# A transformer layer on one core: first score chunks moved into the projection phase, the barrier between the phases taken out, work for absent groups removed, last additions unordered

## The edit

The step 1 chunks of unit 0 are made in blocks 6 to 13 of phase 1, six to a block in three pairs, in the two banks that hold the transposed tokens (`bT`). Batch 0's Q and K stacks, its first V and the first expert's weights are loaded during phase 1, for which buffers are laid out in another order. The `phase` semaphore and its waits are gone, so each engine goes on by the semaphores of the data it needs. Unit 0 does its first transposition as part `P` in slot 33 and its expert parts from slot 35 on. Batch element 0 has no `W` parts, unit 31 no `T`, no step 1 and no maxima for a next unit; all 32 units have a plan of their own, with `S1` of a batch element's last unit inside the slots. The last four additions wait for the rows of `S1` of unit 31 and not for each other, and the last two have buffers of their own.

```diff
-        WO_AT = [["W0"], ["W1", "W2"], ["W3"], []]
-        USES = []  (...one list for the four groups, used for every batch element)
+        def parts_of(u):
+            b, g = u // NG, u % NG
+            first = ["P"] if u == 0 else []
+            wo = WO_AT[g] if b else []
+            nxt = ["T"] if u + 1 < U else []
+            return first + ["H0", "H1", "H2", "H3"] + wo + ["S0"] + nxt + ["S1"]
...
+        FFN0 = 35
+        def plan(u):
...
+                if u == U - 1:
+                    n1 = 0
...
+            first = FFN0 if u == 0 else 0
...
+                fill = [max(0, round(max(o, level) - w)) if slot >= first else 0
+                        for slot, (o, w) in enumerate(zip(others, own))]
...
+            if u == 0:
+                fill[FFN0 - 2] += WORK["P"]
...
+        def wo_rows(b, r):
+            if b == B - 1 and r >= 2:
+                return pt[0][:, r - 2, :].rearrange("p (t c) -> p t c", t=2)
+            return wob[r % 2][:, :, :]
+
+        EARLY = list(range(6, 14))
+        def early_chunks(n, pair):
+            return [6 * EARLY.index(n) + 2 * pair + i for i in range(2)] if n in EARLY else []
...
# SyncE
+            for n in range(NB):
+                loads(n // 2, n % 2)
+                stores(n // 2, n % 2)
+                if n == 3:
...
+                    for g in range(2):
+                        load_stack(ks[g], 1, TERMS_K, 0, g, qk_ready[g])
+                        load_stack(qs[g], 0, TERMS_Q, 0, g, qk_ready[g])
+                    sp.wait_ge(rw1_lo, 1)
+                    load_w1(0)
+                    load_v(0, 0, 0)
+                if n == NB - 2:
+                    store_max(0, 0, 0)
...
-            sp.wait_ge(phase, 5)
...
+                if u == 0:
+                    for i in range(PB):
+                        sp.wait_ge(scat[i], 16 + 128 * (NB // PB))
+                    load_disp(0, 0)
...
# GpSimd: additions of the attention's rows
+                    if u == U:
+                        add_wo(B - 1, r, add_done(ADD[(U - 1, "S1")]))
+                    else:
+                        add_wo(u // NG - 1, r, add_done(ADD[(u, k)] - 1))
...
-            for t in (attc, atth, attl):
-                o = nc.gpsimd.memset(t[:, :, :].bitcast(F32), 0.0)
...
# ScalarE: before it writes a W part's rows
-                    act.wait_ge(added, add_done(b, ADD[(r - 2, f"W{r - 2}")]) if r >= 2 else add_done(b, -1))
+                    if r < 2 or u < U:
+                        n = [i for i, (v, kk) in enumerate(ADDS) if kk in (f"W{r}", f"W{(r + 2) % 4}") and i < ADD[(u, k)]]
+                        act.wait_ge(added, add_done(n[-1]) if n else add_done(-1))
...
# VectorE, phase 1
                 if n:
                     positions(n - 1)
+                early(n, 0)
                 if n + 1 < NB:
                     for c in range(KC):
                         low(c, n + 1, (n + 1) % 2)
                 if n + 2 < NB:
                     statistics(n + 2, n % 2, n // 2 + 2)
+                early(n, 1)
                 dve.wait_ge(l_ready, n + 1)
                 nc.vector.tensor_copy(ltp[:, :], bL[:, :]).then_inc(lt_done, 1)
+                early(n, 2)
+                if n == NB - 2:
+                    late_max(0, 0)
+                    max_parts(0, 0)
                 rest(n, 0)
...
-            dve.drain().then_inc(phase, 1)
...
# TensorE, phase 1
+            def early(n, pair):
+                for i in early_chunks(n, pair):
+                    if i == 0:
+                        pe.wait_ge(qk_ready[0], 192)
+                    s1_chunk(0, i // HG, i % HG, 0, bT)
...
                     for m in range(MH):
+                        if m == 4:
+                            early(n, 0)
...
                     if n + 1 < NB:
+                        if n in EARLY:
+                            pe.wait_ge(s1_max, APART + 2 + early_chunks(n, 0)[1] + 1)
                         transposes(n + 1, (p + 1) % PB)
...
+                    if n in EARLY:
+                        pe.wait_ge(lo_done, 2 * n + 4)
+                        early(n, 1)
...
                     o.then_inc(l_ready, 1)
+                    early(n, 2)
...
-            for s in range(NS):
-                for j in range(HG):
-                    s1_chunk(0, s, j, 0)
-                if s == 5:
-                    pe.wait_ge(s1_max, APART + 2 + 16)
-                    nc.tensor.transpose(bAV[0][0:16, 0:P], mxA[0]...)
-            pe.wait_ge(phase, 5)
...
# TensorE, phase 2
+            for u in range(U):
...
+                for slot in range(NS * HG):
...
+                    s2_chunk(u, s, j, g)
+                    if u + 1 < U:
+                        s1_chunk(u + 1, s, j, g1, bS1)
+                    if u == 0 and slot == 0:
+                        places(NB - 1)
...
+                    for k, lo, hi in slices(u, slot):
+                        part(u, k, lo, hi)
-                    if g == NG - 1:
-                        part(b, g, "S1", 0, 4)
-                        av_step(u, NS - 1, g)
-                        part(b, g, "S1", 4, WORK["S"])
+            av_step(U - 1, NS - 1, NG - 1)
             for r in range(4):
...
+                part(U, f"W{r}", 0, WORK["W"])
```

More of the change, by code:

```diff
@@ L336, in layer_kernel @@
         M_AT = {"M1": 1, "M0": 25}
-        def plan(g):
-            parts = [k for gg, k, _ in USES if gg == g and not (g == NG - 1 and k == "S1")]
+        FFN0 = 35
+        def plan(u):
+            g = u % NG
+            parts = parts_of(u)
             total = sum(WORK[k[0]] for k in parts)
@@ L379, in schedule, with slices, after, unended @@
             return slots, ends
[L381 to L392, removed]
-        def att_value(b, gg, c):
-            return 4 + 4 * b + {(0, 0): 2, (0, 1): 3, (1, 0): 4, (1, 1): 5}[gg, c]
-        def later(i, p, by, of):
-            return ((p + by) % of, (PB // of) * i + (p + by) // of)
+        SCHEDULE = [schedule(u) for u in range(U)]
+        def slices(u, slot):
+            return SCHEDULE[u][0][slot]
+        def after(u, slot, kinds, lag):
+            return [k for k, z in SCHEDULE[u][1].items() if k[0] in kinds and slot == z + lag]
+        def unended(u, kinds, lag):
+            return [k for k, z in SCHEDULE[u][1].items() if k[0] in kinds and NS * HG <= z + lag]
+        def att_value(b, gg, c):
+            return 4 * b + {(0, 0): 1, (0, 1): 2, (1, 0): 3, (1, 1): 4}[gg, c]
+        def wo_rows(b, r):
[5 more added lines that the diff above has]
+            return [6 * EARLY.index(n) + 2 * pair + i for i in range(2)] if n in EARLY else []
         def wq_given(k, s):
@@ L507, in _ @@
+            for k in range(4):
+                sp.wait_ge(q_stored[k], 16 + 16 * NB)
+            sp.wait_ge(v_stored, 16 + 16 * 4 * NB)
+            sp.wait_ge(s_outx, 16 * B)
             for i in range(2):
                 sp.wait_ge(x_ready[i], 16 * B)
[L509 to L512, removed]
-            sp.wait_ge(phase, 5)
[L516 to L522, removed]
@@ new lines, in _ @@
+                if g == 1 and b + 1 < B:
+                    sp.wait_ge(w2_split, 4 * (b + 1))
+                    load_w1(b + 1)
+                pack(u, 0)
+                if u + 1 < U:
+                    store_max(u + 1, 0, (u + 1) % NG)
+                if g == NG - 1 and b + 1 < B:
+                    sp.wait_ge(w1_split, 4 * (b + 2))
+                    load_w2(b + 1)
+            pack(U - 1, 1)
+            sp.wait_ge(added, add_done(len(ADDS) - 1))
+            for i in range(4):
+                sp.wait_ge(qk_ready[i], 192 * B)
@@ L577, in _ @@
+            for i in range(2):
+                sp.wait_ge(v_ready[i], 16 * U // 2)
+                sp.wait_ge(xd_ready[i], 16 * U // 2)
+            sp.wait_ge(w2_ld, 16 * B)
+            sp.wait_ge(m_rows[0], 16 * MROWS * (U + 1))
             for c in range(2):
@@ new lines, in _ @@
+            for n in range(NB):
+                if n + 2 < NB:
+                    inverse_deviation(n + 2)
+                for k in range(4):
+                    third(n, k)
+                if n == NB - 1:
+                    for i in range(4):
+                        low_w(0, i, w1_hi, w1_split, w1h, w1l)
+                pool.wait_ge(slot_ready, n + 1)
+                settled()
+                for k in range(2):
+                    scatter(n, k)
+            pool.wait_ge(added, 16)
@@ new lines, in _ @@
+            pool.wait_ge(s_outx, 16 * B)
+            for u in range(U):
+                b, g = u // NG, u % NG
+                for slot in range(NS * HG):
+                    if slot % HG == HG - 1 and slot // HG in DIAG:
+                        mask(u, slot // HG)
+                    for k in after(u, slot, "W", 1):
+                        part(u, k)
+                    for k in after(u, slot, "H", 2):
+                        part(u, k)
+                    for k in after(u, slot, "S", 2):
+                        part(u, k)
```

(101 more changed lines are left out.)

562 lines of the change are left out of this document (191 added, 371 removed).

## What the kernel has to compute

```python
x = L0_attn_x                                   # (8, 1024, 256)
xn = _layernorm(x)
x = x + attn(xn, w_qkv, w_o) + ffn(xn, rw1, rb1, rw2, rb2, ew1, eb1, ew2, eb2)

def attn(x, w_qkv, w_o):                        # 16 heads of 16, causal
    q, k, v = split(x @ w_qkv)
    scores = where(causal, q @ k.T / sqrt(256), -1e30)
    return softmax(scores) @ v  @ w_o

def ffn(x, ...):                                # 8 experts, top 2, capacity 1024
    logits = relu(x @ rw1 + rb1) @ rw2 + rb2
    vals, ids = top_k(logits, 2); probs = softmax(vals)
    pos = cumsum(one_hot(ids)) - 1              # place of each token in its expert
    disp = zeros(8, 1024, 256).at[ids, pos].add(x, where pos < 1024)
    eo = relu(disp @ ew1 + eb1) @ ew2 + eb2     # per expert
    return sum over the 2 choices of eo[ids, pos] * probs
```

## The kernel as it stood

| | before |
|---|---|
| median of three runs | 1834.78 us (1833.71 to 1835.95) |
| the profiled execution, its own time | 1835.39 us |
| span of its profile | 1833.6 us |
| busy over the span: PE, DVE, ACT, POOL | 1751.1, 1388.1, 1162.8, 837.7 us |
| 276 to 322 us (phase 1): PE, DVE busy of 46 | 46.00, 30.43 us |
| 412 to 460 us (between the phases): PE, DVE busy of 48; granted clock | 30.79, 38.26 us; 0.54 |
| 900 to 1500 us (phase 2): PE, DVE, ACT busy of 600 | 589.66, 483.33, 424.78 us |
| 1790 to 1834 us (end): PE busy of 44; granted clock | 21.97 us; 0.78 |

### One profiled run, no edit

How to read it: one execution, slowest core, us unless ns; L and a number is a source line. 1 busy time by engine, 2 the same in 40 slices (tenths; PEclk the granted TensorE clock), 3 DMA queues, 4 the chain that set the end, 5 groups by cost and what they waited for, 6 DMA issues and landing times. The chain is left out here.

```text
span 1833.6 us, 36070 instructions
## 1 busy us (share of the span) xinstructions
PE 1751.1 (95%) x12166; PEld 1105.4 (60%) x12166; DVE 1388.1 (76%) x4133; ACT 1162.8 (63%) x2435; POOL 837.7 (46%) x834
## 2 busy tenths in 40 slices
PE   4999999996999999999999999999999999999995
PEld 3777777771565565556655665565556556655653
DVE  5676666658788788878887887888788878878883
ACT  3455554551777777766667777777666667777772
POOL 5455555554443543353444345443534444454333
PEclk9999999995999999999999999999999999999997
DMA  9565555475455635445444546354454446463653
GB/s 306 182 201 162 172 162 171 151 173 147 68 102 82 113 65 104 73 91 100 71 89 79 111 78 113 69 105 74 91 95 76 78 77 114 73 115 67 111 83 55
DMA packets 162632, 203.88 MB, mean 111 GB/s; under 512 B 27195, under 2 KB 136387, under 8 KB 162320
## 3 DMA queue, kind: packets, MB, share of 16 engines
q1 hardware_dynamic: 137136, 178.69, 43.3%
q0 software_dynamic: 25312, 22.90, 8.2%
HBM read 118.84 MB, written 94.96 MB: 117 GB/s over the span
## 5 line engine op out<-in xcount | busy, mean ns | idle before, releaser
L861 ACT ACTIVATE pt<-bank 128x512 f32<-128x512 f32 (+3 forms) x1536 | 746.8, 494 | 390.2 <-PE bank L1369 362.4
L1131 DVE CUSTOM_DVE_ANT_0 bank<-bank,causal 128x128 f32<-128x128 f32 (+3 forms) x1056 | 519.3, 498 | 203.2 <-PE bank L1358 181.8
L1358 PE MATMUL bank<-ks,qs 96*128 96x512 bf16 (+3 forms) x1584 | 528.9, 334 | 23.3 <-DVE mxB L1131 8.8
L1369 PE MATMUL bank<-qs,ks 98*128 98x512 bf16 (+3 forms) x1536 | 518.1, 337 | 12.8 <-ACT pt L861 10.3
L1134 DVE TENSOR_REDUCE mxB<-bank 128x1 f32<-128x512 f32 x528 | 354.7, 688 | 53.7 <-PE bank L1358 48.7
L1369 PEld LDWEIGHTS bank<-qs,ks 98*128 98x128 bf16 x1536 | 148.6, 97 | 310.8 <-ACT pt L861 221.5
L687 POOL TENSOR_SCALAR_AFFINE_SELECT pt<-pt 128x512 f32<-128x512 f32 x256 | 167.4, 654 | 352.6 <-ACT pt L861 351.4
L1390 PE MATMUL bank<-pt,vh 128*32 128x512 f32 (+3 forms) x3072 | 327.3, 498 | 0.0
L1358 PEld LDWEIGHTS bank<-ks,qs 96*128 96x128 bf16 x1584 | 156.7, 99 | 74.7 <-DVE mxB L1131 36.7
L710 POOL TENSOR_TENSOR hl<-hf,hh 128x512 fp32r<-128x512 f32 x128 | 162.9, 1278 | 35.0 <-ACT hh L902 34.8
L1254 PE MATMUL bank<-w2l,hh 128*128 128x256 f32 x512 | 173.4, 339 | 0.0
(11 more groups left out here) (158 smaller groups left out, 3243.0 us busy)
## 6 DMA issues: line engine op xcount, KB each, us to landing
ks<-qk_parts SPq DMA_DIRECT2D x204, 128.0 KB, 4.4
qs<-qk_parts SPq DMA_DIRECT2D x204, 128.0 KB, 7.1
qk_parts<-qst SPq DMA_DIRECT2D x64, 384.0 KB, 2.6
wstage<-in_L_ffn_ew_dram SPq DMA_DIRECT2D x18, 1024.0 KB, 6.3
vh<-v_ones SPq DMA_DIRECT2D x33, 512.0 KB, 3.6
v_ones<-vst SPq DMA_DIRECT2D x64, 256.0 KB
out_dram<-wob POOLq DMA_DIRECT2D x36, 256.0 KB, 4.5
xd<-disp SPq DMA_DIRECT2D x33, 272.0 KB, 8.7
```

Of the source, the lines that this page charges most:

```text
L861: nc.scalar.activation(pt[s % 2][:, j, 0:nq], bS2[j % 2][:, 0:nq], ACT.Exp, scale=RS).then_inc(exp_done, 1)
L1131: nc.vector.tensor_tensor_reduce(bank, bank, causal[:, 512 - nk:512], 1.0, LOWEST, ALU.add, ALU.max, accum_out=dst).then_inc(s1_max, 1)
L1358: o = mm(bank[:, 0:nk], qs[g][0:KR, qt // 4, j, P * (qt % 4):P * (qt % 4 + 1)], ks[g][0:KR, kc, j, 0:nk], start=True, stop=True)
L1369: o = mm(bank[:, 0:nq], ks[g][0:KR + MROWS, kt // 4, j, P * (kt % 4):P * (kt % 4 + 1)], qs[g][0:KR + MROWS, c, j, q0 - 512 * c:512], start ...
```

## Forecast, written ahead of the run

The prediction took TensorE to bound both phases, but not the handover and the end. Gains of 20 (handover), 7 (step 1), 5 (W projections), 1 (S1) and 7 (end) made 40 us, so 1795 us, range 1780 to 1811.

## On the chip

The edit saved 0.58% of the run time.

The changed kernel takes 1823.95 us (median of 4 runs, 1822.56 to 1825.58) against 1834.97 us before: ratio 0.9942, 95% interval 0.9927 to 0.9956. It is 11 us faster where 40 were forecast. The profiled execution took 1822.64 us, its span is 1820.9 us.

A forecast was written before the change was run, and what follows sets the result against it.

The forecast's parts named there:

- The handover: From phase 1's last projection to step 2 of unit 0: moving 48 score chunks into phase 1 gains 20 us net.
- new stalls: In phase 1, TensorE waits for VectorE's reductions in the shared banks: 5 us.
- The chunks' own price: In phase 1, the 48 moved chunks cost TensorE 8 to 9 us, stalls not included.
- The price of squeezing unit 0's expert work: Unit 0 squeezes all its expert work into its last 13 slots, which gives back about 8 us.
- Absent work and the end: Unit 31 loses its step 1, counted as 7 us; at the end, unordered additions save 7 us.
- The unordered additions: At the end, the last addition starts at about 1821 instead of 1828.06 us: 7 us.
- Leaving out step 1 for a unit 32: In unit 31, 8 to 16 us of TensorE work goes, counted as 7 us.
- the zero projections outside unit 0: Four projections W vanish, one of them at the end's low clock: 5 us in all.
- `S1` inside the slots: Spreading S1 over the slots gains 1 us.

## Review

### Why the forecast of 40 us came out as 11 us

**The handover was wrong by its sign.** The forecast let the moved score chunks bring unit 0 forward and counted 20 us for it; it looked for new stalls in one place only, the two banks that the chunks share with the transposed tokens, and allowed 5 us there; the loads that the moved chunks need it put at nothing. Measured, unit 0 ended 12.1 us later than before, and no matmul's wait is recorded in those banks. The main cause is the order of transfers: the change puts 26 transfers (both score stacks, weights, V) into SyncE's queue ahead of the token load of a later block. VectorE waited 23.7 us for these tokens and TensorE 22.1 us for VectorE; with the 26 spread over six blocks and nothing else changed the kernel took 1802.8 us (two runs near 1798, two near 1807.6) instead of 1824.0 us, and with all 26 in one burst behind that load 1806.7 us. The load was issued at 143.38 us and VectorE could start at 162.19 us, 18.8 us later; in the kernel before, the token load of that block landed 5.0 us after its issue. This agrees with the Trainium skill, page "DMA: Bandwidth & Descriptors", section "Queues, rings and completion order": on each DMA engine descriptors are taken in the order of their ring. The load also left later: SyncE issued the 26 first, so it went out 10.8 us after its time in the kernel before (143.38 against 132.58 us), and the DMA engines were full (share 0.98 or more) from 130 to 165 us.

**The second cause is a wait that the barrier had hidden.** The forecast saw that unit 0 would have to wait for VectorE to finish the last block, and did not ask the same of GpSimd. GpSimd's first mask of unit 0 stood behind four splits of the first expert's weights and eight scatters of the last block; TensorE waited 9.57 us for it. With the first masks ahead of those and nothing else changed the kernel took 1812.1 us, and with this and the spread preload together 1792.0 us. So these two orders cost 32 us. That 1792.0 us lies near the forecast of 1795 us is partly luck: in that run the handover saved 18.0 us, near the 20 forecast, but 5 to 6 of them are a gain from buffer addresses (below) that the forecast did not count, and the other stages gave 26.1 us where 20 were forecast.

**The chunks' own price was right.** With the preload cut so fine that it caused no stall, the nine stretches from the logit copy of block 5 to that of block 14 took 219.9 us in all, against 9 x 23.55 us for stretches without chunks: 8 us for all 48 chunks with whatever they stall, where the forecast had 8 to 9 us for the chunks and 5 us of stalls beside them.

**The price of squeezing unit 0's expert work was too low.** It was put at 8 us; with both orders mended unit 0 lasts 60.4 us against 45.2 us before, 15 us more. TensorE is busy 54.3 of these 60.4 us, with 311 matmuls at a mean clock of 0.78, against 44.0 us with 304 matmuls at 0.95. An estimate from these two rows, busy time by the ratio of the clocks, gives 44.0 x 0.95 / 0.78 = 53.6 us, so the lower clock could be some 10 of the 15 us. That is not shown: idle matmuls that held the clock at 1.00 shortened the stage by 0.5 us only, but took 16.1 us of TensorE themselves. Neither a finer preload nor earlier weights brought the kernel clearly below 1792.0 us. The cause stays open.

**Absent work and the end: right sum, other parts.** Forecast were 14 us for unit 31 and the end, measured 17.0 us. The unordered additions are worth 7.1 us in the kernel before (forecast 7). Leaving out step 1 for a unit 32 gave 2.3 us, not 7: that term was mis-sized. Unit 31's last exponentials did end 5.5 us earlier in that run, but the last addition of expert rows started only 3.4 us earlier, behind the addition ahead of it. Unnoticed was GpSimd's splitting of weights for a ninth expert, ahead of the additions of the last expert rows; leaving out these weights (load, rounding and splits) gave another 4.4 us. About 3 us of the 17 were not taken apart. Units 1 to 30 got 7.8 us shorter where some 5 were forecast (the zero projections outside unit 0, and `S1` inside the slots); the two were not tried apart.

**A gain that nobody counted.** 5 to 6 us of the change come from addresses alone: the kernel before with only its phase 1 buffers in the new order took 5.7 us less, with one of them widened by 32 bytes 5.1 us less. Without them the changed kernel would, by these numbers, be some 5 us faster than before, not 11.

### What to carry to other kernels

Work that is moved earlier brings its loads along: look for what stands behind them in the same queue, and put them in small pieces behind the loads that the running stage waits for. A barrier that goes also uncovers each engine's own order, so go through all engines for work of the old stage that now stands ahead of the first work of the new one. And before an engine's last useless work is called harmless, see whether something on the end's chain comes after it in that engine's order.

### What the hardware showed that was not expected

Alignment of a matmul's operands. In the kernel before, a buffer of 32 bytes to a partition leaves the large buffers behind it in phase 1, the transposed tokens among them, 32 bytes past a multiple of 64 (by the sizes of the buffers ahead of them). Widening that one buffer to 64 bytes, with no instruction changed, brought the 512-column matmuls on these tokens from 234 to 230 ns apart, a block from 23.9 to 23.5 us and the kernel from 1834.1 to 1829.0 us (ratio 0.9972, 0.9960 to 0.9983). The new order of the buffers, which also puts the tokens at a multiple of 64, gave the same 23.5 us a block in the kernel before.

Small VectorE operations stretched by GpSimd. While GpSimd finished its last subtraction of phase 1 (until 446.30 us) and began to split the first weights (446.25 us, four in 4.95 us), two 128x32 products of VectorE took 2.30 us that take 0.29 us before the change with GpSimd idle. VectorE's first reductions in unit 0 come behind them, and TensorE waited 3.46 us for one of these at 449.08 us.

```profile
445.26 2.30 DVE L1092 TENSOR_TENSOR sel<-oh,cand 128x32 f32<-128x32 f32 x2
```

```profile
419.62 0.29 DVE L1077 TENSOR_TENSOR sel<-oh,cand 128x32 f32<-128x32 f32 x2
```

The first line is of the changed kernel, the second of the kernel before. The Trainium skill, page "SBUF — State Buffer", section "Who interferes with whom", calls the port pair that the two engines share an exclusive lock. The trace agrees: the products took 1.08 and 1.30 us, ending at 446.34 and 447.56 us, and the GpSimd instructions beside them ended at 446.30 and, by 4.95/4 = 1.24 us for a split, at 447.49 us. In the run that moved the splits beside VectorE's placing of the last block, four such operations on two inputs took 1.01 to 1.27 us each in place of 0.15 to 0.19 us.
